# Layer 2's routing moved into the retention, and nine of its shared jobs put last

### What is the reference?

```python
x = x + 0.5 * ffn(layernorm(x))        # layer 1
x = x + retention(layernorm(x))
x = x + 0.5 * ffn(layernorm(x))        # layer 2, the same weights

def ffn(x):
    shared = gelu(x @ Wfc_s + bfc_s) @ Wproj_s + bproj_s
    topk_p, topk_i = top_k(softmax(x @ Wr), 2)      # 8 experts
    gate = topk_p / sum(topk_p), at topk_i
    return shared + sum_e (gelu(x @ Wfc[e] + bfc[e]) @ Wproj[e] + bproj[e]) * gate[:, e:e+1]

def retention(x):                       # 16 heads, keys 8 wide, values 16 wide
    q, k, v, g = projections of x
    scores = (q @ k.T) * decay_mask
    ret = (scores / clip(abs(scores).sum(-1), 1, 50000)) @ v
    return ((ret * rsqrt(mean(ret * ret) + eps)) * g) @ W_o + b_o
```

### Which lines change?

- In the retention, from sequence 4 on, the rows of sequence b - 4 are normalised on VectorE, turned on TensorE (step 3), copied by ScalarE (step 4), scored (step 5) and the scores taken (step 6). That is done for 28 sequences, tiles 0 to 13. The turned rows and the scores stand in PSUM bank 4, which the retention's own mix uses in steps 6, 7 and the next sequence's 1 and 2; the next mix waits until the scores are taken.
- The first half is chosen, counted and placed in sequences 20 to 23, and half of its scatters (32) are issued in sequences 24 to 31; the other 32 follow after the retention.
- Layer 2's jobs start when the last sequence is updated. Tiles 8 to 13 were normalised once into a small ring for scoring, and are normalised again beside the jobs (`restore_rows`); tiles 14 and 15 are normalised, turned and scored beside the jobs. The second half is counted at job 8, placed at job 10, and its slots are computed by job 13 (before: 14, 16, 19).
- Layer 2's order of jobs is 7 shared, 20 routed of the first half, 20 of the second, 9 shared. Its last gathers are combined four a job from job 50 on.
- The first routed job of each half has its weights loaded before its rows, not after.

```diff
-TURN_AT, SPLIT_AT, COUNT_AT, PLACE_AT = 3, 4, 14, 16
-ROUTING_STEPS = {12: 7, 13: 6, 15: 1, 17: 12, 18: 12, 19: 12}
-SHARED_FIRST = (TILES, TILES)
+TURN_AT, SPLIT_AT = 3, 4
+COUNT_AT, PLACE_AT = (14, 8), (16, 10)
+ROUTING_STEPS = ({12: 7, 13: 6, 15: 1, 17: 12, 18: 12, 19: 12}, {6: 7, 7: 6, 9: 1, 11: 12, 12: 12, 13: 12})
+SHARED_FIRST = (TILES, 7)
+BESIDE = (HALF_TILES, TILES - 2)
+RESTORED = (8, 9, 14, 15, 10, 11, 12, 13)
+LATE_SEQS, LATE_BY = 28, 4
+LATE_COUNT, LATE_PLACE, LATE_SCATTER = 21, 22, 24
+LATE_EACH = 4
+LATE_FIRST = LATE_EACH * (SEQS - LATE_SCATTER)
+LATE_STEPS = {**{(20, p): 2 for p in range(6)}, (20, 6): 1, (21, 6): 1, (22, 2): 1, (22, 6): 2, (22, 7): 4, (23, 0): 4, (23, 1): 4,
+              (23, 2): 4, (23, 3): 3, (23, 4): 3, (23, 5): 2, (23, 6): 2, (23, 7): 3}
...
+    late_ps = pb(4)
+    banks = ({"counts": counts_ps, "total": total_ps, "position": turn_ps},
+             {"counts": late_ps[0:BLOCKS, TB * P + TB * NE:TB * P + (TB + 1) * NE],
+              "total": late_ps[:, TB * P + (TB + 1) * NE:TB * P + (TB + 2) * NE], "position": pb(6)})
...
+    def nth_beside(layer, t):
+
+        return t if layer == 0 else TILES + t - BESIDE[1]
+
+    def wait_for_rows(engine, layer, t):
+
+        if layer == 0:
+            engine.wait_ge(xn_done, SUB * (t + 1))
+        elif t < HALF_TILES:
+            engine.wait_ge(late_xn, SUB * (t + 1))
+        else:
+            engine.wait_ge(xn_done, SUB * (TILES + RESTORED.index(t) + 1))
+
+    def banks_of(q):
+
+        return banks[q == 2]
...
     def sync_jobs(sp, layer):
         for job in of_layer[layer]:
-            if job["routed"]:
+            if job["routed"] and job["k"] % HALF_JOBS == 0:
+                place_up(sp, job)
+                load_job(sp, job)
+            elif job["routed"]:
                 load_job(sp, job)
                 place_up(sp, job)
...
+    def late_seq(b):
+
+        return b - LATE_BY if 0 <= b - LATE_BY < LATE_SEQS else None
+
+    def late_rows(s, j):
+
+        return xn_rows(TB * s + j) if s < SEQS // 2 else ring[:, TB * (s % 2) + j, :]
+
+    def late_turn(pe, b):
+        s = late_seq(b)
+        if s is None:
+            return
+        pe.wait_ge(late_xn, TB * (s + 1))
+        for j in range(TB):
+            last = pe.transpose(late_ps[:, j * P:(j + 1) * P], late_rows(s, j), ident)
+        last.then_inc(late_turned, 1)
+
+    def late_score(pe, b):
+        s = late_seq(b)
+        if s is None:
+            return
+        pe.wait_ge(late_xf, s + 1)
+        if b == LATE_COUNT:
+            count_rows(pe, 2)
+        if b == LATE_PLACE:
+            total_rows(pe, 2)
+        for j in range(TB):
+            last = pe.matmul(late_ps[:, TB * P + j * NE:TB * P + (j + 1) * NE], xf_late[:, j * P:(j + 1) * P], wr[:], start=True, stop=True)
+        last.then_inc(late_scored, 1)
+
+    def late_place(pe, b):
+        place_rows(pe, 2)
+
+    def late_cleared(pe, b):
+
+        if late_seq(b) is not None:
+            pe.wait_ge(late_taken, late_seq(b) + 1)
+        if b == LATE_COUNT:
+            pe.wait_ge(route, PLACE * 2 + ROUTE + 2)
+        if b == LATE_PLACE:
+            pe.wait_ge(route, PLACE * 2 + ROUTE + 3)
+
+    def late_placed(pe, b):
+
+        if b == LATE_PLACE:
+            pe.wait_ge(position_taken, 1)
...
+    def late_take(act, b):
+        s = late_seq(b)
+        if s is None:
+            return
+        act.wait_ge(late_turned, s + 1)
+        if s:
+            act.wait_ge(late_scored, s)
+        act.activation(xf_late[:], late_ps[:, 0:TB * P], ACT.Copy).then_inc(late_xf, 1)
+
+    def restore_rows(act, t):
+
+        act.wait_ge(shift_late, 1)
+        for j in range(SUB):
+            n = SUB * t + j
+            act.activation(xn_rows(n), x[:, n, :], ACT.Identity, bias=shifted_late[:, n - HALF:n - HALF + 1],
+                           scale=rstd_late[:, n:n + 1]).then_inc(xn_done, 1)
...
     def scalar_between(act, layer, i):
-        t = HALF_TILES + i - 2
-        if HALF_TILES <= t < TILES:
-            act.wait_ge(shift_done, HALF_TILES * layer + t - HALF_TILES + 1)
+        t = RESTORED[i] if layer == 1 and i < len(RESTORED) else BESIDE[0] + i - 2 if layer == 0 else TILES
+        if layer == 1 and HALF_TILES <= t < BESIDE[1]:
+            restore_rows(act, t)
...
+    late_routing = {}
+
+    def late_vector(dve, b, p):
+
+        s = late_seq(b)
+        if p == 1 and s is not None:
+            dve.wait_ge(late_rstd, s + 1)
+            if s >= SEQS // 2 + 2:
+                dve.wait_ge(late_turned, s - 1)
+            for j in range(TB):
+                n = TB * s + j
+                dve.tensor_scalar(late_rows(s, j), x[:, n, :], mv_late[:, n, 0:1], rstd_late[:, n:n + 1],
+                                  ALU.subtract, ALU.mult).then_inc(late_xn, 1)
+        if p == 6 and s is not None:
+            dve.wait_ge(late_scored, s + 1)
+            dve.tensor_copy(logits_late[:, TB * s:TB * s + TB, :].rearrange("p n e -> p (n e)"), late_ps[:, TB * P:TB * P + TB * NE])\
+               .then_inc(late_taken, 1)
+        s = late_seq(b + 1)
+        if p == 6 and s is not None:
+            dve.wait_ge(m["ret_updated"], s + 1)
+            for j in range(TB):
+                dve.bn_stats(stats_late[:, j, :], x[:, TB * s + j, :]).then_inc(late_stats, 1)
+            dve.wait_ge(late_stats, 2 * TB * s + TB)
+            for j in range(TB):
+                dve.bn_aggr(mv_late[:, TB * s + j, :], stats_late[:, j, :]).then_inc(late_stats, 1)
+        if (b, p) in LATE_STEPS:
+            routing = late_routing.setdefault(2, choose_and_place(dve, 2))
+            for _ in range(LATE_STEPS[b, p]):
+                next(routing, None)
+
+    def vector_resume(dve):
+
+        known = TB * LATE_SEQS - HALF
+        dve.scalar_tensor_tensor(shifted_late[:, 0:known], mv_late[:, HALF:TB * LATE_SEQS, 0], -1.0, rstd_late[:, HALF:TB * LATE_SEQS],
+                                 ALU.mult, ALU.mult).then_inc(shift_late, 1)
...
+    def scatter_rows(pool, q, ks):
         layer, half = q // 2, q % 2
-        pool.wait_ge(slots_done, q + 1)
-        pool.wait_ge(xn_done, SUB * (TILES * layer + HALF_TILES * (half + 1)))
-        if layer == 0:
-            pool.wait_ge(cleared[half], 16 * HALF_JOBS)
-        for k in range(BLOCKS):
-            if half == 0 and k % 5 == 3 and k // 5 < HALF_TILES:
+        if ks[0] == 0:
+            pool.wait_ge(slots_done, q + 1)
+            if q == 2:
+                pool.wait_ge(late_xn, HALF)
+            else:
+                pool.wait_ge(xn_done, SUB * (TILES * layer + HALF_TILES * (1 if layer else half + 1)))
+            if layer == 0:
+                pool.wait_ge(cleared[half], 16 * HALF_JOBS)
+        for k in ks:
+            if q == 0 and k % 5 == 3 and k // 5 < HALF_TILES:
                 row_scale(pool, layer, HALF_TILES + k // 5)
+            if q == 2 and k in (LATE_FIRST + 1, LATE_FIRST + 5):
+                row_scale(pool, layer, BESIDE[1] + (k > LATE_FIRST + 1))
             pool.indirect_dma_start(m["x_slot_rows"][half], slots_of(half, k), xn_rows(half * HALF + k // 2), None)\
                 .then_inc(scattered[half], 16)
...
+    def late_pool(pool, b, place):
+        s = late_seq(b + 1)
+        if b >= LATE_SCATTER and place:
+            at = LATE_EACH * (b - LATE_SCATTER) + (place - 1) * LATE_EACH // 2
+            scatter_rows(pool, 2, range(at, at + LATE_EACH // 2))
+        if place == 2 and s is not None:
+            pool.wait_ge(late_stats, 2 * TB * (s + 1))
+            pool.tensor_tensor(veps_late[:], mv_late[:, TB * s:TB * s + TB, 1], eps[:, 0:TB], ALU.add).then_inc(late_var, 1)
+            pool.wait_ge(late_var, s + 1)
+            pool.tensor_tensor(rstd_late[:, TB * s:TB * s + TB], veps_late[:], half_neg[:, 0:TB], ALU.pow).then_inc(late_rstd, 1)
...
                     pe.wait_ge(v_done, b + 1)
                     if not first(b):
                         pe.wait_ge(r_evicted, b)
+                    late["late_cleared"](pe, b)
...
                     if not first(b):
                         mix(b - 1, 1 - par, 1, 0)
+                    if b == LATE_PLACE:
+                        pe.wait_ge(gated_t_done, b - 2)
+                        late["late_place"](pe, b)
                 if p == 2 and not first(b):
                     mix(b - 1, 1 - par, 1, 1)
                     add_up(b - 1, 3)
                 if p == 3:
                     if after(b, 2):
                         project_out(b - 3)
+                        pe.wait_ge(r_evicted, b)
+                        late["late_turn"](pe, b)
                     if before_end(b, 2):
                         project_qk(b + 2, par)
                 if p == 4:
                     if not first(b):
                         turn_r(b - 1)
                 if p == 5:
+                    late["late_score"](pe, b)
...
                 if p == 4:
+                    late["late_take"](act, b)
...
         @block.tensor
         def _(pe):
```

(136 more changed lines are left out.)

51 lines of the change are left out of this document (37 added, 14 removed).

### What did one profiled run look like?

How to read it: one execution, slowest core, us unless ns; L and a number is a source line. 1 busy time by engine, 2 the same in 40 slices (tenths; PEclk the granted TensorE clock), 3 DMA queues, 4 the chain that set the end, 5 groups by cost and what they waited for, 6 DMA issues and landing times.

```text
span 1545.8 us, 31133 instructions
## 1 busy us (share of the span) xinstructions
PE 1326.0 (86%) x10776; PEld 1027.1 (66%) x10776; DVE 1092.5 (71%) x2304; ACT 1003.2 (65%) x1846; POOL 930.4 (60%) x744
## 2 busy tenths in 40 slices
PE   5798899989994999999999999778999997999600
PEld 5576778878883666666666666466887786888500
DVE  6777886657884888888878787477777765688622
ACT  1476578868882777777777777416656786788500
POOL 2388418744672588878555555525871588266576
PEclk9999999999996899999999999858999999999955
DMA  9614357756763554545344443000114675677522
GB/s 288 168 46 169 123 162 212 213 170 185 216 207 99 178 173 142 168 150 160 138 138 138 138 140 136 1 1 25 40 44 147 189 232 150 190 217 216 148 80 75
DMA packets 204988, 224.53 MB, mean 145 GB/s; under 512 B 17824, under 2 KB 159520, under 8 KB 204832
## 3 DMA queue, kind: packets, MB, share of 16 engines
q1 hardware_dynamic: 146208, 167.98, 35.4%
q0 software_dynamic: 16384, 33.59, 7.2%
q10 hardware_dynamic: 42240, 20.98, 4.6%
HBM read 132.29 MB, written 90.19 MB: 144 GB/s over the span
## 4 chain that ended last, share of the span: by engine, by line
PE 39%; POOL 13%; issue 8%; DVE 4%; ACT 2%; DMA 1%; ACTq 0%; SPq 0%; POOLq 0%; DVEq 0%
POOL x_slots L854 9%; PE psum L1035 7%; PE psum L1054 6%; PE psum L1069 6%; POOL ring L866 2%; PE psum L1109 2%; PE psum L1006 2%; PE psum L1080 1%; PE psum L1101 1%; PE psum L381 1%; PE psum L383 1%; PE psum L382 1%; PE psum L1007 1%; PE psum L1008 1%; PE psum L400 1%
## 5 line engine op out<-in xcount | busy, mean ns | idle before, releaser
L866 POOL DMA_INDIRECT ring<-y_slots,slot x256 | 276.6, 1081 | 177.8 <-DMA y_slots<-ffn_y_rows 67.5
L794 DVE TENSOR_TENSOR ffn_h_lo<-ffn_h,ffn_h_hi 128x1024 fp32r<-128x1024 f32 x224 | 274.5, 1225 | 7.8
L854 POOL DMA_INDIRECT x_slots<-ffn_xn_late,slot x128 | 160.3, 1252 | 131.1 <-DVE slot L740 92.7
L504 ACT ACTIVATE ffn_h<-psum,ffn_w_up 128x512 f32<-128x512 f32 (+1 forms) x384 | 214.9, 616 | 21.2 <-PE psum L383 16.9
L854 POOL DMA_INDIRECT x_slots<-xn_early,slot x128 | 151.2, 1182 | 90.3 <-DVE slot L740 53.6
L1464 POOL TENSOR_TENSOR ret_ssum<-ret_ssum,ret_power 128x32 f32<-128x32 f32 x32 | 174.3, 5447 | 42.9 <-DVE ret_ssum L1372 42.7
L784 DVE TENSOR_TENSOR ffn_x_lo<-psum,ffn_x_hi 128x512 fp32r<-128x512 f32 x112 | 77.1, 689 | 166.4 <-ACT ffn_x_hi L479 165.9
L1204 ACT ACTIVATE ret_absed<-ret_masked 128x1536 f32<-128x1536 f32 x128 | 190.0, 1484 | 1.5 <-PE psum L1069 0.4
L1348 DVE TENSOR_TENSOR ret_masked<-psum,ret_mask 128x512 f32<-128x512 f32 x256 | 174.2, 681 | 21.9 <-PE psum L1035 17.7
L1198 ACT ACTIVATE ret_masked<-psum 128x256 f32<-128x256 f32 x256 | 96.9, 380 | 104.3 <-DVE ret_masked L1348 103.8
L792 DVE CAST ffn_h_hi<-ffn_h 128x1024 fp32r<-128x1024 f32 x224 | 154.7, 691 | 4.1 <-PE psum L402 3.8
(11 more groups left out here) (176 smaller groups left out, 3084.6 us busy)
## 6 DMA issues: line engine op xcount, KB each, us to landing
ffn_w_up<-up_rows SPq DMA_DIRECT2D x96, 514.0 KB, 4.1
qk_copies<-ret_parts SPq DMA_DIRECT2D x128, 256.0 KB
ret_qk<-qk_copies SPq DMA_DIRECT2D x32, 1024.0 KB
ffn_xj<-x_slots SPq DMA_DIRECT2D x80, 256.0 KB, 4.3
y_slots<-ffn_y_rows ACTq DMA_DIRECT2D x80, 256.0 KB
x_slots<-ffn_y_rows SPq DMA_DIRECT2D x40, 256.0 KB, 4.1
up_rows<-ffn_w_down SPq DMA_DIRECT2D x8, 512.0 KB, 4.1
ring<-y_slots,slot POOLq DMA_INDIRECT x256, 3.0
```

What stands on the lines that cost most here:

```text
L504: last = act.activation(to[:, cols], up_ps[c % UP_RING][:, cols], ACT.Gelu_apprx_tanh, bias=added[:, c:c + 1])
L794: dve.tensor_tensor(h_lo[s][:], buf[:], h_hi[s][:].bitcast(F32), ALU.subtract).then_inc(lo_done, 1)
L854: pool.indirect_dma_start(m["x_slot_rows"][half], slots_of(half, k), xn_rows(half * HALF + k // 2), None)\
L866: pool.indirect_dma_start(ring[:, k % G_RING, :], None, m["y_slot_rows"][half], slots_of(half, k % BLOCKS))\
```

### How long did it take before?

| what | value |
|---|---|
| median of the runs | 1550.24 us |
| the profiled execution's own time | 1547.58 us |
| its span | 1545.8 us |
| TensorE matmuls busy | 1326.0 us (86%) |
| VectorE busy | 1092.5 us (71%) |
| ScalarE busy | 1003.2 us (65%) |
| GpSimd busy | 930.4 us (60%) |
| mean granted TensorE clock | 0.935 of full |

### Did it help?

New time over old: 0.9851, so faster.

The kernel after takes 1527.58 us, the median of four runs (1523.84 to 1527.68); before it was 1550.24 us. The ratio is 0.9851, with a 95% interval of 0.9835 to 0.9866: 22.7 us or 1.5% faster. The forecast was 1508 us in a range of 1488 to 1532 us, so the range holds the time, and its middle is 20 us too low. The profiled execution of after took 1527.64 us, its span is 1524.7 us.

What follows compares the result with a forecast made beforehand. Three stretches of layer 2 were taken as not bound by TensorE's job work, while the retention's TensorE was full; 1550 - 46 + 42 + 4 - 42 = 1508 us, range 1488 to 1532 us.

Steps and rivals of the forecast that it cites:

- The serial stretch between retention and jobs goes: Layer 2, from 1003.45 us to the first hidden split at 1056.42 us: of 53 us, 46 go, about 7 stay as fill.
- The retention grows by 42 us: Retention, TensorE already full: 25 us of turns and scores, 4 of counting and placing, 13 of waits are added.
- The turns and scores of 28 sequences: Retention, TensorE: 0.9 us for a sequence's two turns and scores, 25 us for 28.
- The rest of that term, 4 us to count and place and 13 us of waits: Retention: counting and placing add 4 us; waits for the mix's borrowed PSUM bank and GpSimd's scatters are allowed 13 us.
- The way in which the change could have been slower: Retention: bank's round trip stalls each of 28 sequences 3 us, lowers TensorE's clock; grows 130 us, 1596 us; slower chance 0.06.
- The tail is 42 us shorter: After the last job: 32 gathers in 46 us instead of 64 gathers within 88 us, 42 us less.
- the 40 blocks that were counted: Tail: 24 blocks are combined beside the last shared jobs, 40 remain, 8 of them in the ring.
- Net 4 us more in the jobs: Layer 2's jobs: 11 us of turns and scores leave, first wait shrinks by 3, new wait of 18 us comes.
- The 11 us for the turns and scores that leave: Layer 2's jobs: six tiles' turns and scores no longer run there, 11 us less.
- the wait for the first scattered rows shrinks by 3: Layer 2's jobs: the wait for the first scattered rows gets 3 us shorter.
- The second half's scatter makes a new wait of 18 us: Layer 2's jobs: scatter takes 100 us, starts about 104 us in, is wanted after about 190; new wait 18 us.

### Why was the prediction right on the direction and 20 us off?

The measured gain of 22.7 us comes from one half of the change and is held down by the other. **Routing the first half of layer 2 inside the retention is the gain**: with the whole change but the new order of jobs (all 16 shared jobs first, as before) the kernel took 1520.1 us against 1549.2 us of before in the same session, 1.9% less. **Putting nine shared jobs last gives it no more as the change stands**: with them it took 0.45% longer than without, because the 41 us that the tail loses come back as 43.3 us in which TensorE stands before the first routed job of either half and waits for scattered rows. With one of these waits removed (below) the order was worth 9 us, 1511.4 against 1520.1 us.

The range of 1488 to 1532 us held the time, partly by luck: four stages missed by 34 us in all to the bad side, and the retention by 13 us to the good side.

- *The serial stretch between retention and jobs goes, 46 us: right.* It went from 55.4 to 13.5 us, 41.9 less. The first job still starts after a pause, and the granted clock over these 13.5 us was 0.65.
- *The retention grows by 42 us: it grew by 28.9, and the term that was too large is the work, not the waits.* The turns and scores of 28 sequences were put at 25 us, 0.9 us a sequence, from the busy time of one instruction at half clock. In the trace after, their busy time is 27.8 us (a sequence has two turns and four score instructions; half of the times at half clock would have given 1.12 us, not 0.9). But a sequence took only 0.47 us longer, 15.75 instead of 15.28 us, so all 28 cost 13 us. Busy times of neighbouring matmuls overlap (those of TensorE sum to 699 us in the 495 us from 545 to 1040 us), so the busy time of an instruction is not its price.
- *The rest of that term, 4 us to count and place and 13 us of waits: about right in size, in part for another reason.* The four sequences in which the first half is chosen, counted and placed took 17.2 us longer, 15.4 without their turns and scores. The counting and placing matmuls are 3.7 us busy, TensorE waited for the borrowed bank 4.7 us, and at the mean granted clock of 0.93 from 820 to 920 us it lost about 7 us (an estimate), which the sum had no term for. The bank held it up in two of 28 sequences only, both among the four in which VectorE has the choosing and placing to do as well and takes the scores late; that this is why is read from the timeline, and no run moved those steps. GpSimd's scatters cost the retention nothing: the full sequences beside them took 15.75 us too. The way in which the change could have been slower, 3 us of waiting in each sequence and a lower clock, came true in two sequences.
- *The tail is 42 us shorter: right.* 88.8 to 48.1 us; exactly the 40 blocks that were counted were left to combine (35 gathers were still to be issued, not 32).
- *Net 4 us more in the jobs: wrong, it was 23.9.* The 11 us for the turns and scores that leave are right: without the waits for scattered rows the jobs got 11.8 us shorter. The failed step is "the wait for the first scattered rows shrinks by 3", from 7.6 us; it grew to 19.1. It was worked out as if GpSimd issued its 32 remaining scatters without a break after the retention. But the diff puts a scale step behind the first of them, and that step needs VectorE's statistics of tile 14, which VectorE takes behind the first job's hidden rows. GpSimd stood 18.6 us there, and TensorE 19.1 us in consequence. With the two scale steps put 12 and 14 scatters later, and nothing else changed, TensorE's wait was 4.1 us, about what had been forecast, and the kernel took 1511.4 us, 16 us less. The step was in the diff and VectorE's place for the statistics in the code; what the forecast did not ask is when that input is ready: GpSimd comes to the step 18.6 us before it is.
- *The second half's scatter makes a new wait of 18 us: right in kind, 24.2 us in size.* It was reckoned from three numbers, slots 104 us into the jobs, 100 us of scatter, rows wanted at 190 us, and these give 14, not 18. Measured, the rows were wanted 77.7 us after the slots (86 in the forecast), the scatter took 99.0 us and the load of the rows 2.8. With the first wait nearly gone it is still 23.0 us, so it isn't a consequence of the first. With all 16 shared jobs in front, the waits for scattered rows were 0.8 us in all: it is the price of putting the second half's first job nine jobs earlier, while its slots come only six jobs earlier.
- *Layer 1 was left out of the sum: wrong by 8.7 us.* The diff changes the order of two loads for the first routed job of each half, in both layers. In layer 2 the rows come late anyway, and the weights may go first. In layer 1 the rows were ready, and the weights held them up: the first turn of a routed job came at 186.4 instead of 181.8 us, the retention's first output projection at 557.8 instead of 549.1. With the order put back in layer 1 alone, the latter came at 550.7 us and the kernel took 1521.1 us, 6.5 us less. Of the 7.1 us between these two positions 4.8 are TensorE's wait for the rows and about 2.4 the half clock behind it.

With both repaired the kernel took 1500.9 us. The forecast of 1508 us left out these two costs, 16 and 6.5 us by the runs, put 6 us too little on the second wait and 4 us too much on what goes after the retention, while it charged 12 us too much for the turns and scores in the retention.

### What carries over to other kernels?

When work is pulled forward, look at each instruction of a fixed-order engine that stands among the pulled ones: one small step that waits for an engine still busy elsewhere holds up everything queued behind it, and it belongs where its input is ready, not where the loop had it. Price a reorder of jobs by what it uncovers as well as by what it covers: here the same 17.7 us of standing cost nothing with 16 jobs in front and 15 us with seven. An edit in code that two stages share is to be priced in both. And work that is added to a full engine is priced by the distance from one piece to the next in a trace, not by the busy time of one: here that distance was half of it (0.47 us a sequence for 0.99 us of busy time).

### What did the runs show of the hardware?

A stand of TensorE costs its own length and some time at the lower clock, and the longest stand does not have the longest time at it. In the windows of the kernel after, around the 19.13 us wait, behind the 24.16 us one, and behind the 2.58 us one in the retention:

```profile
1088.00:1106.00 18.00, 0.00 (x0) 0.00 (x0) 0.00 (x0) 0.00 (x0) 14.63 (x13) 0.62 0.20 65
1106.00:1109.00 3.00, 2.64 (x11) 2.44 (x12) 0.85 (x2) 1.49 (x4) 1.62 (x1) 0.50 0.79 229
1109.00:1113.00 4.00, 4.00 (x24) 3.51 (x23) 3.01 (x5) 1.88 (x5) 0.00 (x0) 0.96 0.20 59
```

```profile
1271.00:1275.00 4.00, 3.66 (x13) 3.27 (x14) 0.69 (x1) 1.20 (x2) 1.69 (x1) 0.50 0.82 245
```

```profile
895.00:900.00 5.00, 5.00 (x37) 2.82 (x37) 4.12 (x10) 2.63 (x4) 4.13 (x1) 0.50 0.66 213
```

A granted clock of 0.50 is the lower of its two levels (1.2 GHz). Behind the 19.13 us it lasts about 3 us of work, behind the 24.16 us about 5 us (to 1276.3), and behind the 2.58 us about 10 us (891 to 901), though there the clock was still 1.00 when TensorE took up work. Half of these times is what they cost, an estimate: 1.5, 2.6 and 5 us. What sets the length no run shows. Behind the 2.11 us wait at 834 us the clock stayed at 1.00 for 16 us of full work and was at 0.50 from 850 to about 853.5 us; whether that belongs to the wait is open. In the kernel with both repairs, with the same waits for the bank, the clock from 820 to 920 us was 0.97 and not 0.93, so this part of the cost is not the same in every run.

A scatter of 128 rows takes GpSimd 1.26 us from one start to the next while TensorE and VectorE stand (ten in a row from 1088.54 to 1101.18 us). Beside routed jobs it was 1.58 us on average (49 from 1171.01 to 1248.56 us): of the 64, 25 took 1.30 to 1.67 us themselves instead of about 1.0, and all 25 lay beside at least 0.7 us of VectorE's work, the others beside 0.3 us on average. That VectorE is the cause no run shows. The second wait rests in part on that rate: at 1.26 us each the 64 would have been issued in 80 instead of 95 us, and 16 of its 24.2 us would be gone, by this estimate.
